# A selective scan in steps: where the exponentials lie, which engine multiplies, and when U may start

### What is the reference?

```python
e = emb_table[x]; h = einsum(e, proj_w)                  # embedding, projected to 256 columns
xn = layernorm(layernorm(h)); x_main, z = split(xn @ W_in.T)
x_conv = silu(causal_conv(x_main) + conv_b)
dt = softplus(x_conv @ W_dt.T + b_dt); Bm = x_conv @ W_B.T; Cm = x_conv @ W_C.T
def step(h, inp):                                        # 256 steps, one after the other
    A_bar = exp(A * dt_t[..., None])                     # 256 channels x 64 states
    h = A_bar * h + xc_t[..., None] * B_t[:, None, :]
    y_t = einsum('bdn,bn->bd', h, C_t) + xc_t * Dp
    return h, y_t
y = (scan(step) * silu(z)) @ W_out.T + residual
out = h + ffn(layernorm(h + y))                          # gelu, 1024 hidden, with a low-rank part
```

### What was edited?

The first half's exponential still goes to the ring AR, which now holds that half alone, and GpSimd makes both 256-column products of that half. Both halves' DT of one step go one after the other through one PSUM bank, which alternates from step to step; the second half's exponential is written over its DT in that bank, and VectorE multiplies from there. U of each half waits for its own half's sums. Semaphores are split by halves, and the slots of all tables are set anew (a few of their lines are shown).

```diff
-PE_LATE = {"xm0": 0, "xm1": 2, "z0": 5, "z1": 5, "dt0": 7, "dt1": 8, "bt": 9, "bc": 11, "xt": 13}
+PE_LATE = {"xm0": 2, "xm1": 4, "z0": 7, "z1": 7, "dt0": 8, "dt1": 8, "bt": 9, "bc": 10, "xt": 12}
...
-        AR = sb("AR", [128, A_RING, HALVES, PH * D])
+        AR = sb("AR", [128, A_RING, PH * D])
...
# GpSimd, one step
-                pool.wait_ge(a_ready, exps(T, 0))
-                pool.wait_ge(h_pool_done, T)
-                stand(pool, "pool")
-                cols = slice(0, POOL_COLS)
-                tt(V[:, 0, cols], AR[:, T % A_RING, 0, cols], HR[:, (t - 1) % H_RING, 0, cols], ALU.mult).then_inc(v_pool_done, 1)
+                pool.wait_ge(a_ready[0], T)
+                for g in range(PH):
+                    if g == 0:
+                        pool.wait_ge(h_pool_done, T)
+                    else:
+                        pool.wait_ge(h_done, H_CREDIT + HALVES * (T - 1) + 1)
+                    stand(pool, "pool")
+                    cols = slice(g * D, (g + 1) * D)
+                    tt(V[:, 0, cols], AR[:, T % A_RING, cols], HR[:, (t - 1) % H_RING, 0, cols],
+                       ALU.mult).then_inc(v_pool_done, 1)
...
# ScalarE
-                for e in range(HALVES):
-                    act.wait_ge(dt_ready, HALVES * T + e + 1)
-                    if T > A_RING:
-                        act.wait_ge(v_done, HALVES * (T - A_RING) + e + 1)
-                        if e == 0:
-                            act.wait_ge(v_pool_done, T - A_RING)
-                    f(AR[:, T % A_RING, e], DT[e % len(DT)][:, :], ACT.Exp, scale=ACOL[:, 0:1]).then_inc(a_ready, 1)
+                act.wait_ge(dt_ready[0], T)
+                if T > A_RING:
+                    act.wait_ge(v_pool_done, pool_part(T - A_RING, PH - 1))
+                f(AR[:, T % A_RING], dt_bank(T)[:, :], ACT.Exp, scale=ACOL[:, 0:1]).then_inc(a_ready[0], 1)
+
+            def exp_in_place(T):
...
+                act.wait_ge(dt_ready[1], T)
+                f(dt_bank(T)[:, :], dt_bank(T)[:, :], ACT.Exp, scale=ACOL[:, 0:1]).then_inc(a_ready[1], 1)
...
-                    scan_step(m * TU + t + AHEAD)
...
+                    exp_in_place(m * TU + t + AHEAD)
+                    exp_pool(m * TU + t + AHEAD + 1)
...
# VectorE, one step
-                    for e in range(HALVES):
-                        dve.wait_ge(a_ready, exps(T, e))
-                        dve.wait_ge(h_done, H_CREDIT + HALVES * (T - 1) + e + 1)
-                        cols = slice(POOL_COLS if e == 0 else 0, PH * D)
-                        tt(V[:, e, cols], AR[:, T % A_RING, e, cols], HR[:, (t - 1) % H_RING, e, cols],
-                           ALU.mult).then_inc(v_done, 1)
+                if T:
+                    dve.wait_ge(a_ready[1], T)
+                    dve.wait_ge(h_done, H_CREDIT + HALVES * T)
+                    tt(V[:, 1], dt_bank(T)[:, :], HR[:, (t - 1) % H_RING, 1], ALU.mult).then_inc(v_done, 1)
                 dve.wait_ge(y_done, T + 1)
+                dve.wait_ge(u_ready, HALVES * T + 1)
+                for g in range(PH):
+                    if T:
+                        dve.wait_ge(v_pool_done, pool_part(T, g))
+                    cols = slice(g * D, (g + 1) * D)
+                    tt(HR[:, t % H_RING, 0, cols], V[:, 0, cols], u_bank(T, 0)[:, cols],
+                       ALU.add).then_inc(h_pool_done if g == 0 else h_done, 1)
...
+                    dve.wait_ge(v_done, T)
+                dve.wait_ge(u_ready, HALVES * T + 2)
+                tt(HR[:, t % H_RING, 1], V[:, 1], u_bank(T, 1)[:, :], ALU.add).then_inc(h_done, 1)
...
# TensorE
-                pe.wait_ge(h_done, HALVES * (T + 1))
-                for g in range(PH):
-                    for e in range(HALVES):
+                for e in range(HALVES):
+                    pe.wait_ge(h_done, HALVES * T + e + 1)
+                    for g in range(PH):
...
-                if T > 1:
-                    pe.wait_ge(a_ready, exps(T, e) - len(DT))
...
+                if e == 0:
...
+                    if T > len(DT):
+                        pe.wait_ge(v_done, T - len(DT))
+                else:
+                    pe.wait_ge(a_ready[0], T)
+                mm(dt_bank(T)[:, :], SEL[:, q, :], DTR[:, n % 2, h, PH * e:PH * (e + 1)], start=True, stop=True
+                   ).then_inc(dt_ready[e], 1)
...
-                    for e in range(HALVES):
-                        scan_dt(m * TU + t + AHEAD + 1, e)
+                    scan_dt(m * TU + t + AHEAD, 1)
+                    scan_dt(m * TU + t + AHEAD + 1, 0)
```

More of the change, by code:

```diff
@@ L47 @@
 AHEAD = 2
-POOL_COLS = 256
 LORA_ROWS = 4 * S
@@ L73 @@
 }
-PE_EARLY = {"embT": 22, "h0": 24, "xnT": 31}
-PE_LATE = {"xm0": 0, "xm1": 2, "z0": 5, "z1": 5, "dt0": 7, "dt1": 8, "bt": 9, "bc": 11, "xt": 13}
[L83 to L86, removed]
-ACT_EARLY = {"embT": 24, "h0": 26}
@@ L88 @@
[L88 to L98, removed]
-             "lo_dt": 25}
[L100 to L104, removed]
@@ L105 @@
-SP_NEXT = {"rows1": 5}
+PE_EARLY = {"embT": 23, "h0": 24, "xnT": 31}
+PE_LATE = {"xm0": 2, "xm1": 4, "z0": 7, "z1": 7, "dt0": 8, "dt1": 8, "bt": 9, "bc": 10, "xt": 12}
+PE_BACK = {"yT": 3, "wo0": 6, "wo1": 7, "hnT": 10, "s": 13, "hid0": 15, "hid1": 16, "hid2": 17, "hid3": 18,
+           "hid4": 19, "hid5": 20, "hid6": 22, "hid7": 22, "q": 25, "out1a": 26, "out1b": 27, "out1c": 28,
+           "out1d": 28, "out0a": 28, "out0b": 28, "out0c": 29, "out0d": 29}
+PE_HALF = {"yT": 21, "wo": 24, "hnT": 30, "s": 31}
@@ new lines @@
+ACT_EARLY = {"embT": 24, "h0": 26}
+ACT_LATE = {"xnT": 1, "xm": 7, "cv0": 7, "silu": 8, "dtx": 9, "na": 10, "e": 10, "bc": 12, "xt": 13, "hi_xb": 14,
+            "ln": 15, "mid_xb": 19, "hi_dt": 23, "mid_dt": 24}
+ACT_BACK = {"store": 4, "yT": 6, "hnT": 11, "hid0": 16, "hid1": 18, "hid2": 18, "hid3": 19, "hid4": 20, "hid5": 21,
+            "hid6": 23, "hid7": 23, "gelu": 25}
+ACT_HALF = {"yT": 24, "hnT": 31}
+DVE_EARLY = {"st1": 29, "xa": 29, "st2": 29, "xn": 30}
+DVE_LATE = {"carry": 0, "cv1": 8, "cv2": 8, "cv3": 8, "wl": 17, "dt": 20}
@@ new lines @@
+DVE_BACK = {"gate": 1, "h1": 9, "hn": 10, "columns": 13, "sm": 15, "qm": 28, "out": 31}
+DVE_HALF = {"gate": 17, "h1": 26, "hn": 30, "sm": 31}
+POOL_EARLY = {"gather": 11, "rs1": 30, "hres0": 30, "hres1": 30, "rs2": 30}
+POOL_LATE = {"w": 16, "r1_xb0": 16, "r1_xb1": 19, "cl0": 19, "cl1": 20, "lo_xb0": 23, "lo_xb1": 24, "r1_dt": 24,
+             "lo_dt": 25}
+POOL_BACK = {"rs": 10, "permute": 11}
+POOL_FILL = {"cs1": 5, "cs2": 12, "cs3": 22, "cs0": 27}
+POOL_HALF = {"rs": 28}
+SP_LATE = {"hi": 12, "mid": 12, "lo": 12, "hi_dt": 16, "mid_dt": 16, "lo_dt": 20, "rows0": 21, "decay0": 21,
+           "decay1": 21}
@@ L107 @@
+SP_NEXT = {"rows1": 7}
 LORA_SLOT = 12
@@ L232, in build @@
         decay_rows = [[sem(f"decay_rows_{par}_{h}") for h in range(T2)] for par in ("even", "odd")]
-        dt_ready = sem("dt_ready")
+        dt_ready = [sem(f"dt_ready_{e}") for e in range(HALVES)]
         lora_rows_loaded = sem("lora_rows_loaded")
@@ L237, in build @@
         u_ready = sem("u_ready")
-        a_ready = sem("a_ready")
+        a_ready = [sem(f"a_ready_{e}") for e in range(HALVES)]
         v_done = sem("v_done")
@@ L284, in rl_count, with pool_part, dt_bank @@
             return (n + 1) * (READS * 16)
-        def exps(T, e):
-            return HALVES * (T - 1) + e + 1
+        def pool_part(T, g):
+            return PH * (T - 1) + g + 1
+        def dt_bank(T):
+            return DT[T % len(DT)]
         def u_bank(T, e):
@@ L432, in load @@
                     elif n > 1:
-                        sp.wait_ge(dt_ready, HALVES * (n - 1) * TU)
+                        for e in range(HALVES):
+                            sp.wait_ge(dt_ready[e], (n - 1) * TU - 1)
                     for i in range(PARTS):
@@ L484, in _ @@
                 for t in range(TU):
+                    if m == 1 and t == LORA_SLOT:
+                        lora_rows()
                     if m:
@@ L490, in _ @@
                             step(m + 1)
-                    if m == 1 and t == LORA_SLOT:
-                        lora_rows()
             for v in range(UNITS - 2, TILES):
@@ L866, in run, with exp_pool @@
                     step(n, first)
-            def scan_step(T):
+            def exp_pool(T):
                 if T >= SEQ:
                     return
-                for e in range(HALVES):
-                    act.wait_ge(dt_ready, HALVES * T + e + 1)
-                    if T > A_RING:
-                        act.wait_ge(v_done, HALVES * (T - A_RING) + e + 1)
-                        if e == 0:
-                            act.wait_ge(v_pool_done, T - A_RING)
-                    f(AR[:, T % A_RING, e], DT[e % len(DT)][:, :], ACT.Exp, scale=ACOL[:, 0:1]).then_inc(a_ready, 1)
+                act.wait_ge(dt_ready[0], T)
[3 more added lines that the diff above has]
+            def exp_in_place(T):
+                if T >= SEQ:
+                    return
+                act.wait_ge(dt_ready[1], T)
```

(43 more changed lines are left out.)

### Where does the old version spend its time?

The page is one execution under the profiler, slowest core; times in us unless marked ns, Lnnn a source line. Parts: engine busy times, 40 slices in busy tenths (PEclk is TensorE's granted clock), DMA queues, the critical chain, the costliest instruction groups (busy, mean ns, idle before and its releaser), DMA issues.

```text
span 850.5 us, 15908 instructions; the slowest of 8 cores (843.1 to 850.5 us)
## 1 busy us (share of the span) xinstructions
PE 686.2 (81%) x5054; PEld 356.0 (42%) x5138; DVE 708.3 (83%) x1578; ACT 496.8 (58%) x833; POOL 339.7 (40%) x427
## 2 busy tenths in 40 slices
PE   1714876788889898888988898888888898879898
PEld 0502321144435444444544443544444453424367
DVE  2133899999788999899999999999989997798851
ACT  1332775468373776568666677477656866445632
POOL 4051446334443447334643364334732363232210
PEclk9855897599889999999999999999999997989999
DMA  6155012510243112430153023401242015300000
GB/s 167 53 125 79 5 29 78 77 28 3 58 87 58 22 29 75 71 50 7 51 108 55 4 57 81 70 17 29 75 70 47 12 50 103 55 1 1 2 13 13
DMA packets 61907, 42.87 MB, mean 50 GB/s; under 512 B 25760, under 2 KB 57600, under 8 KB 60416
## 3 DMA queue, kind: packets, MB, share of 16 engines
q1 hardware_dynamic: 59440, 37.13, 22.8%
q10 hardware_dynamic: 1872, 4.20, 1.8%
q0 software_dynamic: 512, 0.53, 0.3%
HBM read 22.37 MB, written 19.40 MB: 49 GB/s over the span
## 4 chain that ended last, share of the span: by engine, by line
PE 39%; DVE 24%; issue 18%; ACT 8%; another core or an unknown queue 3%; DMA 2%; SPq 2%; POOL 1%; DVEq 1%; ACTq 0%; POOLq 0%
DVE HR L1105 9%; PE Y L1394 7%; DVE V L1093 6%; PE BA L1325 6%; PE DT L1374 6%; PE U L1354 5%; DVE HR L1100 4%; ACT AR L702 4%; PE FB L1298 2%; ACT L700 2%; PE BA L1298 2%; PE FB L1194 2%; PE Y L1388 1%; DMA DTR<-rows_x 1%
## 5 line engine op out<-in xcount | busy, mean ns | idle before, releaser
L702 ACT ACTIVATE AR<-DT,ACOL 128x512 f32<-128x512 f32 x510 | 321.2, 684 | 260.3 <-PE DT L1374 142.4
L645 POOL TENSOR_TENSOR V<-AR,HR 128x256 f32<-128x256 f32 x255 | 188.0, 737 | 416.4 <-DVE HR L1100 296.9
L1093 DVE TENSOR_TENSOR V<-AR,HR 128x256 f32<-128x256 f32 x510 | 295.4, 620 | 1.5 <-ACT AR L702 1.1
L1105 DVE TENSOR_TENSOR HR<-V,U 128x256 f32<-128x256 f32 (+1 forms) x512 | 259.1, 548 | 0.2
L1394 PE MATMUL Y<-HR,CS 128*32 128x256 f32 x2048 | 172.4, 410 | 0.0
L1354 PE MATMUL U<-RM,LS 18*128 18x256 bf16 x1024 | 104.2, 282 | 77.7 <-DVE HR L1105 67.7
L1374 PE MATMUL DT<-DTR,SEL 128*128 128x512 bf16 x426 | 147.1, 405 | 21.8 <-issue 12.8
L1100 DVE TENSOR_TENSOR HR<-V,U 128x256 f32<-128x256 f32 x256 | 106.4, 415 | 58.5 <-PE U L1354 56.7
L1354 PEld LDWEIGHTS U<-RM,LS 18*128 18x128 bf16 x1024 | 29.3, 93 | 177.2 <-DVE HR L1105 123.0
L1374 PEld LDWEIGHTS DT<-DTR,SEL 128*128 128x128 bf16 x510 | 32.1, 98 | 129.6 <-issue 74.4
L1394 PEld LDWEIGHTS Y<-HR,CS 128*32 128x32 f32 x2048 | 41.1, 110 | 56.5 <-issue 55.6
(11 more groups left out here) (142 smaller groups left out, 729.3 us busy)
## 6 DMA issues: line engine op xcount, KB each, us to landing
RM<-rows_x SPq DMA_DIRECT2D x64, 144.0 KB
LS<-rows_b SPq DMA_DIRECT2D x64, 72.0 KB
rows_x<-HI SPq DMA_DIRECT2D x16, 192.0 KB, 2.4
rows_x<-MID SPq DMA_DIRECT2D x16, 192.0 KB, 2.3
rows_x<-LO SPq DMA_DIRECT2D x16, 192.0 KB, 2.4
DTR<-rows_x SPq DMA_DIRECT2D x96, 32.0 KB, 6.4
W<-in_w ACTq DMA_DIRECT2D x2, 1024.0 KB, 8.0
rows_b<-HI SPq DMA_DIRECT2D x16, 96.0 KB, 2.3
```

The source lines that it names most:

```text
L645: tt(V[:, 0, cols], AR[:, T % A_RING, 0, cols], HR[:, (t - 1) % H_RING, 0, cols], ALU.mult).then_inc(v_pool_done, 1)
L702: return nc.scalar.activation(dst, src, func, **kw)
L1093: tt(V[:, e, cols], AR[:, T % A_RING, e, cols], HR[:, (t - 1) % H_RING, e, cols], ALU.mult).then_inc(v_done, 1)
L1105: tt(HR[:, t % H_RING, e, cols], V[:, e, cols], u_bank(T, e)[:, cols], ALU.add).then_inc(h_done, 1)
```

### How long did it take before?

| | |
|---|---|
| time, median of 3 runs | 852.7 us (852.63 to 852.8) |
| the profiled execution's own time | 852.32 us |
| its span on the slowest core | 850.5 us |
| busy: PE, DVE, ACT, POOL | 686.2, 708.3, 496.8, 339.7 us |
| chain that ended last | PE 39%, DVE 24%, issue 18%, ACT 8% |

### What did the forecast say?

VectorE was taken to set the pace mid-scan, with TensorE limiting the gain. A step falling from 2.95 to about 2.78 us over 255 steps saves 43 us: 852.7 becomes 809 us, range 778 to 846.

### What happened to the run time?

New time over old: 0.9882, so faster.

The changed kernel takes 843.12 us (median of 4 runs, 841.19 to 844.11); the kernel before took 852.75 us (median of 4) beside it. The ratio is 0.9882, 95% interval 0.9863 to 0.9901: faster by 1.2%, about 10 us where about 43 us were forecast. The sign is the forecast one, and 843.12 us lies at the slow end of the range of 778 to 846 us; the size is a quarter of what was said.

A forecast was written before the change was run, and what follows sets the result against it.

The forecast's parts named there:

- The sign: Whole kernel: predicted faster with chance 0.78, the same 0.05, slower 0.17.
- the product that leaves VectorE, and the cheaper operand of the other: VectorE, each scan step: 472 ns product gone, 512-column product about 0.09 us cheaper; 0.56 us a step, 143 us.
- the narrower margins: GpSimd's two 737 ns products delaying sums, and exponentials running fewer steps ahead, stalling TensorE or VectorE: 0.05 us a step charged.
- the product that reads PSUM: VectorE's 512-column product, one operand from PSUM: expected to fall from 769 ns towards the sum's 681, about 0.09 us.
- U by halves: VectorE's 58.5 us idle before its first sum should shrink, as first-half U runs under the second half's sum.
- TensorE keeps all its matmuls: TensorE, mid-scan: needs 2.6 us a step plus gaps, so the step falls to about 2.7 us at best.
- The forecast's sum: Scan step falls from 2.95 to about 2.78 us over 255 steps, 43 us less.

### Why the gain was forecast right in sign and more than four times too large

The main cause: the change takes 89.6 us of work off VectorE, and 79.6 us of that come back on the same engine as waits. 69.4 us of them stand ahead of the product that reads the exponential written in place: its lead is too short to cover the stretches in which TensorE or ScalarE does other work. A longer lead alone was not shown to give the time back, as TensorE is then waited for in another place.

- Forecast: the product that leaves VectorE, and the cheaper operand of the other, are worth 0.56 us a step, 143 us in all. This was mis-sized. It was added up from durations, and VectorE's instructions overlap. The engine's busy time fell from 708.3 to 618.7 us, 0.35 us a step over 255 steps. In a step without other work on VectorE the period fell only from 2.20 to 2.06 us, since the 256-column product had filled the time between a sum and the product that needs that sum's result.
- Forecast: the narrower margins, GpSimd's two products and exponentials that run fewer steps ahead, cost 0.05 us a step. This is the step that failed. The wait for the exponential was seen and named, but priced as a small charge; with the longer wait ahead of the sums it measured 79.6 us, 0.31 us a step. The old kernel's exponentials ran ahead in a ring of four, and VectorE's products waited 1.1 us for them in the whole scan. The new one is written over its DT in one of two banks, behind Y in TensorE's order and behind the first half's exponential on ScalarE, and VectorE waits for it 61.6 us. Two stretches show it: behind the gate, the product on VectorE that must free the bank of Y, DT comes late (1.04 us of wait in one unit, 13.1 us in all seven), and the gelu with its two table loads holds ScalarE for 4.5 us (2.49 us of wait in one unit, 16.9 us in all seven).
- That the short lead makes these waits was tested. With the exponential in a ring again the wait ahead of the product fell from 70.9 to 20.1 us, and what of it ends with ScalarE from 61.6 to 2.6; with the second half's DT moved ahead of Y alone it fell to 44.6, and behind the gate from 13.1 to 0.8. Neither made a faster kernel (892.91 and 868.83 us): VectorE waited 31.1 and 49.0 us longer ahead of its sums, mostly for U from TensorE, and the ring made the product longer. So no run shows what the wait alone is worth in time. With the 32 matmuls of W1 and W2 that the scan carries for each unit left out, it fell only to 65.3 (at the gelu from 16.9 to 16.1), so TensorE's load as a whole makes little of it.
- Forecast: the product that reads PSUM falls from 769 to about 681 ns. Right as a mean: 689. But it is no gain in each step: before the change 225 of the 255 products took 676 to 725 ns, and 30, each beside work of GpSimd, took 978 to 1645; after it none took more than 693. The operand in PSUM was worth more together with GpSimd's second product, which the forecast did not price: with that product, and the exponential still in SBUF, VectorE's product took 968 ns, and the kernel with that part alone took 884.57 us, 31.5 us slower than before.
- The Trainium skill, page "SBUF — State Buffer", section "Who interferes with whom", says that a VectorE instruction with two SBUF inputs contends with a GpSimd instruction that reads SBUF, and that one with at most one SBUF input does not, outside the modes that use both ports. The traces agree: 689 ns with one input from SBUF, 968 and 957 ns with two while GpSimd made two products a step, 769 ns with two while it made one.
- Forecast: U by halves shrinks VectorE's idle time of 58.5 us before the first sum. Partly: the wait for U fell from 56.7 to 45.8 us, but 10.4 us for GpSimd's products and 10.1 us that no release explains came beside it, and the whole is 68.9. The split of U was not run alone, so its own share stays open. The kernel with the exponential back in a ring has the split and the new tables over the one with GpSimd's second product alone, and was no faster for them (892.91 and 884.57 us).
- Forecast: TensorE keeps all its matmuls, needs 2.6 us a step, and lets the step fall to about 2.7 us. The 2.6 was read a little low, as 84 of 510 DT matmuls were missing from the trace of before, and it did not stay: U's matmuls, which go by halves now, keep TensorE busy for 137.0 us where they did for 104.2, and in the middle of the scan TensorE is busy 95 of 100 us. By an estimate from that share its order left some 5 us in 100 to gain there, whatever VectorE does. Without those 32 matmuls a unit the changed kernel took 818.87 us and the old one 838.87, so the distance grew from 10 to 20 us, at a lower granted clock in both. How the remaining waits divide between TensorE's order, ScalarE's tables and the bank itself was not settled.
- The forecast's sum puts the step at 2.78 us; 2.7 us and the charge of 0.05 make 2.75, and the rest has no term.
- The slot tables had no term in the forecast, and they decide the sign: the changed code with the old tables took 887.66 us, with its own 843.12; the old code with the new tables 860.28. With the old tables the change was no faster than GpSimd's second product alone (887.66 and 884.57 us). Code and tables had to be priced together.

### What carries over to other kernels?

Price work taken off a pipelined engine by the engine's busy time or by start-to-start times, not by durations, and look at whether the instruction had hidden a dependence between its neighbours. A buffer that is saved is lead that is lost: before writing a result over its input, find in the trace the longest time for which the producer is held (a table load, a gate, a long matmul) and count how many steps ahead it then stands. When work goes to GpSimd, look at which of VectorE's instructions read two operands from SBUF, and try moving an operand to PSUM together with the work. Where instructions lie in hand-set slots, a change of the code is measured only together with slots set for it.

### What did the runs show of the hardware that was not expected?

- Two 512-column DT matmuls a step, back to back, covered 167.3 us in 255 steps on core 0; with other matmuls between them 208.4 us, at nearly the same granted clock (0.935 and 0.931). TensorE in all was busy for 19.9 us more there, 0.08 us a step.
- With the 32 matmuls of W1 and W2 a unit left out TensorE's mean granted clock was lower, 0.906 of full on the slowest core against 0.932 in the changed kernel. The records have two levels, 2.4 and 1.2 GHz, so by an estimate from these means the share of time at the lower one is twice what is missing to 1: 153 us of 815.3 against 114 us of 839.4. In the old kernel without the same matmuls it was lower still, 0.883 against 0.930. What that took back of the saving was not measured.
- A GpSimd instruction on SBUF became shorter when VectorE's product went to PSUM: its subtraction of 384 columns fell from 1252 to 938 ns (940 with the old tables, 1137 with the exponential back in a ring), while its product stayed at 742 (737 before).
